# The far-right bias added to the block maxima on ScalarE, in place

**Profiler page.** The page is one execution under the profiler, slowest core; times in us unless marked ns, Lnnn a source line. Parts: engine busy times, 40 slices in busy tenths (PEclk is TensorE's granted clock), DMA queues, the critical chain, the costliest instruction groups (busy, mean ns, idle before and its releaser), DMA issues.

```text
span 1504.9 us, 29029 instructions
## 1 busy us (share of the span) xinstructions
PE 1428.9 (95%) x10501; PEld 815.9 (54%) x10502; DVE 929.3 (62%) x1952; ACT 681.0 (45%) x1007; POOL 1180.4 (78%) x542
## 2 busy tenths in 40 slices
PE   6889999999999999999999999999999999998992
PEld 3445555555555555555555555555555555554781
DVE  8676666766676656766677656766676666750111
ACT  2444444544554444444544435444555454443330
POOL 0589999988888878888888878888888888888004
PEclk9999999999999999999999999999999999999555
DMA  5000100001000100001000100000000200010242
GB/s 162 1 10 10 40 31 3 6 1 54 1 8 1 54 3 3 6 2 53 1 8 1 54 3 3 6 28 27 1 3 2 101 4 1 1 30 1 88 122 71
DMA packets 42234, 37.82 MB, mean 25 GB/s; under 512 B 7313, under 2 KB 38417, under 8 KB 42098
## 3 DMA queue, kind: packets, MB, share of 16 engines
q1 hardware_dynamic: 41074, 33.89, 7.3%
q0 software_dynamic: 1024, 2.10, 0.4%
HBM read 29.93 MB, written 6.05 MB: 24 GB/s over the span
## 4 chain that ended last, share of the span: by engine, by line
PE 86%; DVE 6%; issue 5%; POOL 2%; DMA 0%; ACT 0%; SPq 0%; POOLq 0%; DVEq 0%; ACTq 0%
PE sc L654 29%; PE ob L660 27%; PE mb L637 11%; PE pb L621 4%; DVE mx L1129 3%; PE pb L669 2%; PE pb L677 2%; PE pb L630 2%; PE sc L869 2%; PE pb L645 1%; PE pb L686 1%; PE ob L881 1%; PE pb L881 1%; POOL xs L589 1%; DVE mx_all L1142 1%
## 5 line engine op out<-in xcount | busy, mean ns | idle before, releaser
L567 POOL TENSOR_TENSOR p_sum<-p_sum,probs 128x1024 f32<-128x1024 f32 x448 | 1066.2, 2380 | 118.9 <-ACT probs L961 60.1
L1129 DVE TENSOR_REDUCE mx<-mb 128x2 f32<-128x1024 f32 x331 | 404.6, 1222 | 206.1 <-PE mb L637 205.9
L660 PE MATMUL ob<-probs,v_sb 128*64 128x512 f32 x2048 | 488.3, 598 | 0.0
L963 ACT ACTIVATE probs<-sc 128x1024 f32<-128x1024 f32 x256 | 248.8, 1023 | 357.1 <-PE sc L654 203.8
L1134 DVE CUSTOM_DVE_ANT_0 mb<-mb,max_tables_sb 128x512 f32<-128x512 f32 x346 | 232.7, 710 | 157.2 <-issue 157.2
L960 ACT ACTIVATE probs<-sc,e_near 128x512 f32<-128x512 f32 x256 | 176.3, 689 | 309.3 <-PE sc L654 196.2
L637 PE MATMUL mb<-k_hi,q_hi 64*128 64x512 f32 x1008 | 230.9, 453 | 26.7 <-DVE mx L1129 16.6
L660 PEld LDWEIGHTS ob<-probs,v_sb 128*64 128x64 f32 x2048 | 134.8, 137 | 199.8 <-issue 188.1
L637 PEld LDWEIGHTS mb<-k_hi,q_hi 64*128 64x128 f32 x1008 | 95.0, 184 | 255.6 <-issue 155.3
L654 PE MATMUL sc<-q_hi,k_hi 64*128 64x512 f32 x1024 | 205.3, 396 | 0.1
L654 PE MATMUL sc<-q_lo,k_hi 64*128 64x512 f32 x1024 | 203.7, 393 | 0.0
(11 more groups left out here) (124 smaller groups left out, 930.1 us busy)
## 6 DMA issues: line engine op xcount, KB each, us to landing
max_tables_sb<-bias_by_distance SPq DMA_DIRECT2D x16, 576.0 KB, 4.3
w_sb<-in_L_ffn_w SPq DMA_DIRECT2D x58, 128.0 KB, 2.1
e_near<-bias_by_distance SPq DMA_DIRECT2D x16, 384.0 KB, 4.2
sorted_tokens<-zeros SPq DMA_DIRECT2D x1, 1856.0 KB, 12.4
sorted_outputs<-xs SPq DMA_DIRECT2D x7, 256.0 KB, 2.3
y<-in_L_attn_hidden_states SPq DMA_DIRECT2D x4, 256.0 KB, 3.3
out<-y SPq DMA_DIRECT2D x1, 1024.0 KB, 4.5
wqkv<-in_L_attn_Wk SPq DMA_DIRECT2D x8, 64.0 KB, 2.1
```

Source lines behind the costliest of these rows:

```text
L567: pool.tensor_tensor(s[:, :, :], s[:, :, :], ring(r)[:, :, :], ALU.add).then_inc(p_summed, 1)
L660: mm = pe.matmul(ob[rows(h), :], v_sb[vpar][:, u, rows(h)], ring(T * c + u)[:, h, :], start=(u == 0), stop=(u == T - 1), tile_position=(0, ...
L963: act.activation(p[:, :, :], s[:, :, :], ACT.Exp).then_inc(exp_done, 1)
L1129: dve.tensor_reduce(mx[c % 2][:, :, at, b], bank[:, :, :], AX.X, ALU.max).then_inc(mb_done, 1)
```

**Starting point.**

| what | value |
|---|---|
| median time (three runs: 1502.81, 1500.64, 2316.0) | 1502.81 us |
| profiled execution, its own time / its span | 1506.71 / 1504.9 us |
| mean granted TensorE clock | 0.955 |
| busy: TensorE / VectorE / ScalarE / GpSimd | 95% / 62% / 45% / 78% |
| chain that ended last: TensorE / VectorE / issue | 86% / 6% / 5% |
| the two additions in `chunk_maxima` (mx_all), 64 in all: shortest / median / longest | 220 / 234 / 2367 ns |
| its reduction into mcol, 32 in all: median | 189 ns |
| GpSimd's sum of probabilities (L567), 448 in all: mean | 2380 ns |

**Computes.**

```python
xn = layernorm(x)
q, k, v = heads(xn @ Wq), heads(xn @ Wk), heads(xn @ Wv)      # 16 heads x 2048 x 64
bias = rel_emb[bucket(key_position - query_position)]         # constant beyond 91 tokens on either side
attn = softmax(q @ k.T + bias)                                 # no 1/sqrt(d)
a = (attn @ v) @ Wo
e = argmax(xn @ router_w);  g = softmax(xn @ router_w)[e]      # one expert per token
m = (gelu(xn @ w1[e] + b1[e]) @ w2[e] + b2[e]) * g
out = x + a + m
```

**Change tried.**

`chunk_maxima` no longer adds the constant into a second tile. ScalarE adds it to the maxima themselves, in `mx`, as soon as the last far-right maximum of a chunk is formed, which is before its last maximum (the 11th, 13th and 9th of 16 in chunks 0, 1 and 2; chunk 3 has none). That takes 6, 4 and 2 small operations for the three chunks. `mx_all` and the mask `right_side` go, with four fills by GpSimd. The tile owners are worked out in PSUM, and the bank is given free behind the last read.

```diff
+RIGHT_FORMED = [max([n + 1 for n, q in enumerate(MAX_ORDER[c]) if far_right(*q)], default=0) for c in range(CH)]
...
+        def righted_to(i, c):
+            return sum(1 for n in RIGHT_FORMED if n) * i + sum(1 for n in RIGHT_FORMED[:c + 1] if n)
...
@@ GpSimd
-            fill(right_side[:, :, :], 0.0)
-            for b in range(CH):
-                n = sum(1 for t in range(T) if far_right(t, b))
-                if n:
-                    fill(right_side[:, 0:n, b:b + 1], 1.0)
...
@@ ScalarE
+            def right_maxima(c, formed):
+                act.wait_ge(mb_done, formed)
+                for h in range(2):
+                    for b in range(CH):
+                        tiles = sum(1 for t in range(TC * c, TC * (c + 1)) if far_right(t, b))
+                        if tiles:
+                            there = mx[c % 2][:, h, 0:tiles, b]
+                            a = act.activation(there, there, ACT.Identity, bias=max_right[h])
+                a.then_inc(righted, 1)
...
+            act.wait_ge(emax_in, 32)
+            right_maxima(0, RIGHT_FORMED[0])
             act.wait_ge(front_ready, len(FRONT) + 1)
             row(0).then_inc(front_row, 1)
...
                         exponential(i, first, c, BLOCK * b)
                         exponential(i, first, c, BLOCK * b + 1)
+                        if (c, b) in rights:
+                            further, chunk, formed = rights[c, b]
+                            act.wait_ge(emax_in, 32 * (i + further + 1))
+                            right_maxima(chunk, formed)
...
@@ VectorE
-                dve.tensor_reduce(owner[:, :], before_j[:, :, :], AX.X, ALU.add).then_inc(pb_done, 1)
-                dve.wait_ge(pb_done, PREFIX_DONE)
-                dve.tensor_scalar(owner_i[:, :], owner[:, :], float(E - 1), None, ALU.min).then_inc(owners_done, 1)
+                owner = numbers
+                dve.tensor_reduce(owner, before_j[:, :, :], AX.X, ALU.add).then_inc(route, 1)
+                dve.wait_ge(route, 10)
+                dve.tensor_scalar(owner_i[:, :], owner, float(E - 1), None, ALU.min).then_inc(owners_done, 1)
+                dve.wait_ge(owners_done, 1)
+                dve.memset(not_read[:, 2:3], 0.0).then_inc(pb_done, 1)
...
-            def chunk_maxima(i, c, done, chunks):
+            def chunk_maxima(i, c, done):
                 dve.wait_ge(mb_done, done)
-                for h in range(2):
-                    r = dve.scalar_tensor_tensor(out=mx_all[:, h, :, :], in0=right_side[:, TC * c:TC * (c + 1), :],
-                                                 scalar=max_right[h], in1=mx[c % 2][:, h, :, :],
-                                                 op0=ALU.mult, op1=ALU.add)
-                r.then_inc(biased, 1)
-                dve.wait_ge(biased, chunks)
+                if RIGHT_FORMED[c]:
+                    dve.wait_ge(righted, righted_to(i, c))
                 columns = mcol[:, :, :].rearrange("p t (h n) -> p h t n", n=HALF)[:, :, :, 0]
-                dve.tensor_reduce(columns, mx_all[:, :, :, :], AX.X, ALU.max).then_inc(mcol_done, 1)
+                dve.tensor_reduce(columns, mx[c % 2][:, :, :, :], AX.X, ALU.max).then_inc(mcol_done, 1)
```

More of the change, by code:

```diff
@@ L252, in build @@
         mx = [sb(f"mx{p}", [P, 2, TC, CH]) for p in range(2)]
-        mx_all = sb("mx_all", [P, 2, TC, CH])
-        right_side = sb("right_side", [P, T, CH])
         mcol = sb("mcol", [P, TC, P])
@@ L286, in build @@
         before_j = sb("before_j", [P, MT, E])
-        owner = sb("owner", [P, MT])
         owner_i = sb("owner_i", [P, MT], mybir.dt.int32)
@@ L341, in build @@
         pb_done = sem("pb_done")
-        biased = sem("biased")
+        righted = sem("righted")
         mcol_done = sem("mcol_done")
@@ L971, in pair @@
                 highs = [0]
+                rights = {}
+                for at, formed in maxes.items():
+                    for k, (ahead, n) in enumerate(formed):
+                        further, chunk = pair_of(at[0] + ahead)
+                        if n + 1 == RIGHT_FORMED[chunk]:
+                            rights[at] = further, chunk, max_before(i, first, *at) + k + 1
                 for c in range(CH):
@@ L1169, in _ @@
             dve.wait_ge(emax_in, 32)
-            chunk_maxima(0, 0, MAXES, 1)
+            chunk_maxima(0, 0, MAXES)
             def near(i, c, u):
@@ L1207, in max_task @@
                     if n == MAXES - 1:
-                        chunk_maxima(i + further, chunk, done, CH * i + c + 2)
+                        chunk_maxima(i + further, chunk, done)
                 for c in range(CH):
@@ L1279 @@
 FIRST_NEAR = [near_block(*q) for q in MAX_ORDER[0]].index(True)
-PREFIX_DONE = pb_count(pb_tasks(True, False), 0, 3) + 1
 LAST_PB = sum(1 for v in pb_tasks(False, True).values() if v)
 HIGHS = CH + CH
-FIXED = 16
+FIXED = 12
 def constants():
```

**Estimate beforehand.** TensorE was taken to bound the kernel where the change acts. A loop gain of 6 to 9 us, counted as 7, plus at most 0.4 us at the start, gave 1495.5 us, between 1487 and 1504 us.

**Effect.** Faster: a run takes 0.87% less time than it did.

The changed kernel takes 1488.43 us (1484.28 to 1490.72) against 1502.21 us for the kernel before, timed beside it: 13.8 us less, a ratio of 0.9913 with a 95% interval of 0.9892 to 0.9933. That is faster, by less than 2%. One of the five executions of the kernel before took 2316.0 us, and the ratio leaves it out.

A forecast was written before the change was run, and what follows sets the result against it.

The forecast's parts named there:

- TensorE bounds the loop, and VectorE enters only at chunk ends: Steady part of a pair: the chain is matmuls back to back, with VectorE in it only where a chunk's last maxima are gathered.
- The removed work shows as 1.66 us of "issue" before the second operation: Chunk end: first scalar_tensor_tensor stands 1.66 us in issue, second runs 0.23 us; VectorE relieved of about 2 us, TensorE about 1.
- The size of the gain: Whole loop: a third to a half of the 18.8 us cap on TensorE's waits, 6 to 9 us.
- The cap itself: Whole loop: TensorE's 13.6 us of waits for VectorE's reduction plus 5.2 us with no releaser cap the gain at 18.8 us.
- The start was to gain 0.4 us at best: Start of the kernel, where the two removed operations are in the chain: 0.4 us more gain at best.
- The additions on ScalarE fit in its idle time: Per pair, 12 small operations, about 0.35 us each, at most six in a row (2.1 us), fit in ScalarE's idle time.
- The tile owners are worth tenths of a microsecond: Routing of the tile owners, done once: worth tenths of a microsecond, either way.
- The way to a slower time: Three chunks of a pair: six additions delay the exponential behind them, some 1 us each, 24 us in all, about 1520 us.

**Why the prediction was right, and where one step of it was not.**

The main cause of the measured gain of 13.8 us: of the two additions that VectorE made at each chunk end, both with two tensors from SBUF, one was held until the running addition of GpSimd (2.38 us) had ended. It did so at 31 of 32 chunk ends, where it ended 29 to 36 ns behind GpSimd's. At two of the four chunk ends of a pair this delay reached TensorE. With two such operations put back into the changed kernel, their results unused, it took 1504.88 us; with two operations of one SBUF input in their place it took 1488.28 us. With GpSimd's additions shortened from 1024 to 64 elements the kernels before and after took 1478.8 and 1477.29 us. That the number of SBUF inputs decides, and not the kind of operation, no pair of these runs separates.

The Trainium skill (SBUF — State Buffer, Who interferes with whom) states that a VectorE instruction with two SBUF inputs contends with a GpSimd instruction that reads SBUF, that whoever issues first keeps the shared ports for the whole instruction, and that `tensor_reduce` never contends on trn2. By that rule the trace agrees: 220 to 2367 ns for the operations with two inputs, 176 to 190 ns for the reductions put in their place, with GpSimd's additions running in both kernels.

- **TensorE bounds the loop, and VectorE enters only at chunk ends.** Right, in the steady pairs. After the change TensorE is busy 159.99 of the 160 us between 380 and 540; before it was 158.67.
- **The removed work shows as 1.66 us of "issue" before the second operation.** Right that it went with them, but the prediction had no reason for it: it did not see that this time was the first operation's own, held by GpSimd. Their plain work is 0.23 us each.
- **The size of the gain: a third to a half of the 18.8 us that TensorE was seen waiting, 6 to 9 us.** This is the step that missed. From the first normalised output (`o_norm`, one a chunk) to the last, a stretch of 31 chunks, the kernel went from 1272.0 to 1254.1 us: 17.9 us. Without the first chunk and two in which TensorE has a wait of 2.5 to 2.7 us that names no releaser, 28 chunks went from 1156.62 to 1142.17 us, and with GpSimd's additions short the kernel before needs 1142.05 us for them. Another 1.3 us of the 17.9 no run ties to the hold: one of the two chunks set aside won 2.4 us, the chunks at its place in the other pairs 0.9 to 1.1, and its mean granted clock was 0.93 before and 0.96 after. Two things were mis-sized. Nearly every wait on a plain reduction lay behind the held operations: in the steady stretch 9.0 us in 14 waits before, none after. And the listed waits are not what a stall costs. They are about 1.3 us a pair, while three chunks of a pair became 2.28 us shorter. At one chunk end the matmul behind the wait of 0.79 us is charged 0.50 us in the chain where it has 0.23 us without a wait; that makes 1.06 us, and the chunk lost 1.07. At the second the same sum gives 0.78 of 1.03 us; a group of 16 score matmuls behind it took 2.11 us instead of 1.90, which is nearly the rest. At the third chunk end no wait is listed, yet the matmul is charged 0.42 us instead of 0.23, and the chunk is 0.18 us longer.
- **The cap itself** held 5.2 us of waits without a named releaser. They are the same 5.2 us after the change, so that part was no cap on anything. The two errors ran against each other.
- **The start was to gain 0.4 us at best.** It lost 0.8 us: the first row of maxima starts at 44.3 us instead of 43.5. ScalarE takes its work in order and reaches the six additions at 41.98 us, after 2.24 us in which it waited for the router's matmuls; they stand in the chain with 1.26 us, and VectorE waits for them where it made its own two in 0.39 us. Until the first `o_norm` (119.0 us before, 120.5 after) another 0.7 us is lost; there the mean granted clock differs, 0.70 after against 0.90 before between 43 and 60 us, and no run separates it from the change.
- **The additions on ScalarE fit in its idle time.** Right as far as it can be seen. A chunk without any wait lasts 40.9 us, with the additions in it. They last 293 ns each and start 0.19 us apart, less than the 0.35 us assumed. Without them the kernel took 1484.66 us, 3.8 less. In the profiles 1.6 us of the difference lie at the start, 0.6 in the 28 chunks, and 2.9 in one chunk whose mean granted clock was 1.00 without them and 0.96 with them, which one execution of each cannot put down to the additions. The Trainium skill (ScalarE: Activation LUTs, What ACT_TABLE_LOAD costs) gives about 280 ns plus 0.833 ns an element for an operation with a bias from a tile. For 3 or 4 elements that makes an estimate of 283 ns; the trace has 283 to 301 ns.
- **The tile owners are worth tenths of a microsecond.** Too small. The one `tensor_scalar` from SBUF to SBUF went from 1724 to 189 ns, and TensorE's longest wait from 3.5 to 2.1 us. Alone, this part gave a ratio of 0.9995 [0.9982, 1.0008], so it did not make the gain.
- **The way to a slower time, exponentials held back by the six additions,** did not come about: the matmuls list no wait for ScalarE in the steady loop of the changed kernel, and the weight loads wait for its exponentials 11.3 us in all, before and after.

The sum shows how a range can hold a time and a step still miss: 17.9 us won in the loop, 0.8 lost at the start and 0.7 in the rest of the first chunk, 0.3 us lost behind the loop, together the 16.1 us by which the spans of the two profiled executions differ. The forecast was a gain of 7 us, and 13.8 came at the medians, 1.4 us inside the range's lower end: the width of the range held it, not the sum.

**What to carry to other kernels.**

Where GpSimd runs long SBUF operations, look for short VectorE operations whose longest time is many times their median: those with two SBUF inputs, or a `tensor_scalar` from SBUF to SBUF. Three ways took the hold away here: ScalarE did the work, a reduction with one input stood in its place, or the `tensor_scalar` had its input in PSUM. How small the operation is did not matter: one on 16 elements waited until GpSimd's addition on 1024 had ended.
TensorE's listed waits were less than its stalls cost (1.3 against 2.28 us a pair), so compare the length of a period of the chain instead, and set aside periods whose granted clock differs.

**What the runs showed of the hardware.**

- An operation on 16 elements lasted between 220 and 2407 ns, by what GpSimd was doing. The hold is charged to the operation's own duration, not to the idle time before it (1.2 us in all for the 64), and in the chain of waits of the kernel before it appears as 1.66 us of "issue" ahead of the second operation's 0.23 us. VectorE's busy share of 62% held some 38 us of it (53.0 us less 64 times 0.234).
- The conversion from float to integer on 29 elements, SBUF to SBUF with one input, was held as well: 1724 ns beside GpSimd's additions, 181 ns in the same place with short ones, 189 to 191 ns with its input in PSUM.
- VectorE's additions of near biases, with one input in PSUM and one in SBUF, were not held: 882, 610 and 349 ns by size in the kernel before, and 882, 611 and 349 ns with GpSimd's additions short.
- Of two such operations in a row only one was held. In 30 of 31 cases that was the first; the second started 0.04 to 0.05 us before GpSimd's addition ended and took 220 to 225 ns, and GpSimd's next addition began during it.
